# Two places for side units in each slot of an interleaved attention, and expert weights copied to a staging buffer before the matmul

## The diff under test

In attention B each slot gets two named places. TensorE runs the first unit, then the slot's transposes, weighing and projection, then the second unit; ScalarE empties the first unit in the same slot after the exponentials, and the second at the start of the next slot, after that slot's transposed probabilities. ScalarE moves the transposed probabilities three slots after their scores instead of two. On VectorE the query rotations have slots of their own, `combine` stands ahead of the peaks, and several short steps move by one or two slots.

In the experts the hardware loops are unrolled. VectorE copies the 128x512 weights of each block from `w13` into a ring of three staging buffers. The gate and up product takes the staged weights as the stationary operand and the turned rows as the moving one, in two halves of 128 columns, so that its result already lies transposed; the transpose of the activated block and its copy by ScalarE are gone. Each table load takes 8 registers instead of 16, in two alternating sets, and VectorE now has such loads too.

```diff
-    SLOTS_OF = {0: ["G1"], 1: ["T"], 3: ["M0", "P"], 4: ["M1"], 5: ["M2", "R0", "D"], 7: ["M3", "R1"], 8: ["R2", "M4"], 9: ["M5", "R3"],
-                11: ["X", "R4", "M6"], 12: ["L0", "M7", "R5"], 13: ["L1", "R6", "Rt"], 15: ["R7", "G0"]}
+    SLOTS_OF = {0: ("G1", "T"), 1: (None, "M0"), 2: (None, None), 3: ("P", "M1"), 4: ("R0", "M2"), 5: ("R1", "M3"), 6: ("R2", "D"), 7: ("R3", "M4"),
+                8: (None, "M5"), 9: ("R4", "M6"), 10: ("R5", "M7"), 11: ("R6", "X"), 12: ("R7", "L0"), 13: ("L1", None), 14: ("Rt", None), 15: ("G0", None)}
...
+    TURNS = {3: 0, 4: 1, 5: 2, 6: 3, 8: 4, 9: 5, 10: 6, 11: 7}
...
         # TensorE, attention B
-                    if (n := group_at(t, v)) is not None:
-                        weigh(n)
-                    if (n := head_at(t, v, 2)) is not None:
-                        turn(n)
-                    if (n := projections_at(t, v)) is not None:
-                        project(*n)
-                    for name, b in works(t, v):
-                        work(name, b)
+                    for second in range(2):
+                        if second:
+                            if (n := head_at(t, v, 2)) is not None:
+                                turn(n)
+                            if (n := group_at(t, v)) is not None:
+                                weigh(n)
+                            if (n := projections_at(t, v)) is not None:
+                                project(*n)
+                        name, b = work_at(t, v, second)
+                        if name:
+                            work(name, b)
...
         # ScalarE, attention B
+                    if (n := head_at(t, v, 3)) is not None:
+                        move_turned(n)
+                    name, b = work_at(t, v - 1, 1)
+                    if name:
+                        work(name, b)
+                    if v and (n := group_at(t, v - 1)) is not None:
+                        move_ctx(n)
+                    if (n := head_at(t, v, 0)) is not None:
+                        exponentials(n)
+                    name, b = work_at(t, v, 0)
+                    if name:
                         work(name, b)
...
         # TensorE, experts
-                for k in range(KD):
-                    last = nc.tensor.matmul(ps_g[:, s % 2, 0:2 * INNER], rows_t[:, s % 4, k],
-                                            g.w13[:, bass.ds(owner_of(s, 1), 1), k, :].rearrange("p o f -> p (o f)"), start=(k == 0), stop=(k == KD - 1))
+                for half in range(2):
+                    for k in range(KD):
+                        last = nc.tensor.matmul(ps_g[:, j % 2, half * P:(half + 1) * P],
+                                                stage[:, j % STAGES, k, half * INNER:(half + 1) * INNER],
+                                                rows_t[:, j % DEEP, k], start=(k == 0), stop=(k == KD - 1))
...
-                nc.tensor.transpose(ps_o[:, s % 2, D:D + P], act[:, s % 4], ident).then_inc(act_turned, 1)
...
-            pipeline(pe, BLOCKS, [(0, turn), (1, gate_up), (2, turn_act), (3, down)], RING, next_owners)
+            for t in range(BLOCKS + 2):
+                if t < BLOCKS:
+                    turn(t)
+                    if t % RING == 0:
+                        owners[t // RING] = table_lap(pe, g.owner, registers, t // RING, E - 1)
+                if 0 <= t - 1 < BLOCKS:
+                    gate_up(t - 1)
+                if t >= 2:
+                    down(t - 2)
...
         # VectorE, experts
+            def stage_weights(j, owner):
+                wait(dve, gu_ready, j - STAGES + 1)
+                nc.vector.tensor_copy(stage[:, j % STAGES].rearrange("p k f -> p (k f)"),
+                                      g.w13[:, bass.ds(owner, 1)].rearrange("p o k f -> p (o k f)")).then_inc(staged, 1)
...
+            for t in range(-1, BLOCKS + 2):
+                if t + 1 < BLOCKS:
+                    if (t + 1) % RING == 0:
+                        held = table_lap(dve, g.owner, registers, (t + 1) // RING, E - 1)
+                    stage_weights(t + 1, held[(t + 1) % RING])
+                if 0 <= t - 1 < BLOCKS:
+                    activate(t - 1)
+                if t >= 2:
+                    move_out(t - 2)
+                if 0 <= t < TILES + 3:
+                    relocate(t)
```

More of the change, by code:

```diff
@@ L108, in then @@
         self.eng.wait_ge(self.sem, self.i * self.per + self.k)
[L111 to L136, removed]
 class Memory:
@@ L1132, in behind, with work_at @@
         return BEHIND.get(name, -1)
-    order = [(t, name) for t in range(FIRST, LAST) for v in range(HB) for name in SLOTS_OF.get(v, ()) if 0 <= t - behind(name) < B]
+    order = [(t, name) for t in range(FIRST, LAST) for v in range(HB) for name in SLOTS_OF[v] if name and 0 <= t - behind(name) < B]
     bank_of = {(name, t - behind(name)): n % 2 for n, (t, name) in enumerate(order)}
     taken = {(name, t - behind(name)): n // 2 for n, (t, name) in enumerate(order)}
-    def works(t, v):
-        return [(name, t - behind(name)) for name in SLOTS_OF.get(v, ()) if 0 <= t - behind(name) < B]
+    def work_at(t, v, second):
+        t, v = (t, v) if v >= 0 else (t - 1, HB - 1)
+        name = SLOTS_OF[v][second]
+        return (name, t - behind(name)) if name and 0 <= t - behind(name) < B else (None, None)
     def head_at(t, v, lag):
@@ L1186, in attention_b @@
         norm_links, low_links, rope_links = m.sem("norm_links"), m.sem("low_links"), m.sem("rope_links")
-        ready = {name: m.sem(f"{name}_ready") for name in [n for names in SLOTS_OF.values() for n in names]}
+        ready = {name: m.sem(f"{name}_ready") for names in SLOTS_OF.values() for name in names if name}
         left = [m.sem("left_w0"), m.sem("left_w1")]
@@ L1240, in step @@
                             nc.gpsimd.tensor_tensor(inverse[:, c], means[:, c], g.minus_half[:].broadcast_to([P, 2]), ALU.pow).then_inc(inverse_ready, 1)
[L1241 to L1245, removed]
+                    if v >= 13 and 0 <= t + 3 < B:
+                        gather((t + 3) * 2, v - 13)
+                    if v == 0 and 0 <= t + 2 < B:
+                        gather((t + 2) * 2, 3)
+                    if 1 <= v < 5 and 0 <= t + 2 < B:
+                        gather((t + 2) * 2 + 1, v - 1)
+                    if v == 8 and 0 <= t - 1 < B:
                         router.layer_root(pool, t - 1)
-                    if v == 10 and 0 <= t - 1 < B:
+                    if v == 11 and 0 <= t - 1 < B:
                         router.rms_root(pool, t - 1)
@@ L1403, in step @@
                 for v in range(HB):
[L1404 to L1407, removed]
[L1408 to L1413 removed]
+                    if (n := head_at(t, v, 3)) is not None:
[6 more added lines that the diff above has]
+                    if (n := head_at(t, v, 0)) is not None:
+                        exponentials(n)
+                    name, b = work_at(t, v, 0)
+                    if name:
                         work(name, b)
                     if 0 <= t - 1 < B:
[L1416 removed]
+                        if v == 9:
                             router.make_h(act, t - 1, 0)
                             router.make_h(act, t - 1, 1)
[L1419 removed]
+                        if v == 10:
                             router.squares(act, t - 1, 0)
                             router.squares(act, t - 1, 1)
[L1422 to L1423 removed]
+                        if v in (12, 13):
+                            router.grow_x(act, t - 1, v - 12)
                     if v == 1 and 0 <= t - 2 < B:
@@ L1513, in step @@
                         shares(n)
[L1514 to L1520, removed]
                     if 0 <= t + 2 < B:
@@ L1525, in step @@
                             combine((t + 2) * 2 + 1, v - 5)
+                    if v == 7 and 0 <= t - 2 < B:
+                        router.add_shared(dve, t - 2, ps_w[:, bank_of["D", t - 2]], left[bank_of["D", t - 2]])
+                    if (n := head_at(t, v, 0)) is not None:
+                        peaks(n)
+                    if v in TURNS and 0 <= t + 1 < B:
+                        rotate(t + 1, TURNS[v])
+                    if v == 5 and 0 <= t - 1 < B:
+                        add(t - 1)
+                    if 0 <= t + 2 < B:
                         if v == 9:
@@ L1564, in _, with table_lap @@
             read(dve, ("D", B - 1))
-def load_table(eng, table, registers, lap, largest):
-    eng.load(registers, table[0:1, bass.ds(lap * RING, TABLE_PAD + RING)])
-    return [eng.snap(r, min_val=0, max_val=largest) for r in registers]
+def table_lap(eng, table, registers, lap, largest):
+    eng.load(registers[lap % 2], table[0:1, TABLE_PAD + lap * RING:TABLE_PAD + (lap + 1) * RING])
+    return [eng.snap(r, min_val=0, max_val=largest) for r in registers[lap % 2]]
 def ffn_experts(nc, g, tag, load_next, wait_next):
+    DEEP, STAGES, LAPS = 4, 3, BLOCKS // RING
     with ExitStack() as ctx:
         m = Memory(nc, ctx, tag + "_experts")
```

(100 more changed lines are left out.)

20 lines of the change are left out of this document (11 added, 9 removed).

## The program it belongs to

```python
x = x + attention_a(layernorm(x))        # 32 heads of 8, causal
x = x + ffn(layernorm(x))
x = x + attention_b(layernorm(x))        # 16 heads of 128, low-rank q and kv, not causal
x = x + ffn(layernorm(x))

def ffn(h):                              # 2048 tokens, 32 experts, top 4 of them
    n = rmsnorm(h) * norm_w
    weights, ids = top_k(softmax(n @ gate_w.T), 4)
    expert(e, r) = (silu(r @ w13[e][:, :128]) * (r @ w13[e][:, 128:])) @ w2[e]
    shared = (silu(n @ shared_gate_w) * (n @ shared_up_w)) @ shared_down_w
    return h + sum of the four experts' rows times their weights + shared
```

## Where the time went without the edit

| what | before |
|---|---|
| time, median of 3 runs | 1433.69 us (1433.51 to 1436.54) |
| time of the profiled execution, its span | 1441.33 us, 1439.6 us |
| PE, PEld busy over the span | 1105.6 us (77%), 779.4 us (54%) |
| DVE, ACT, POOL busy | 786.6 us (55%), 710.2 us (49%), 580.2 us (40%) |
| experts, DVE: product of silu and up (288 ns), output copy (423 ns) | 192 of each |
| experts, DVE: four steps of relocation, 284, 281, 279 and 153 ns | 16 of each in a stage |
| DVE maximum over 128x512 float32 in attention B | 685 ns, 128 of them |

### Its profile

How to read it: one execution, slowest core, us unless ns; L and a number is a source line. 1 busy time by engine, 2 the same in 40 slices (tenths; PEclk the granted TensorE clock), 3 DMA queues, 4 the chain that set the end, 5 groups by cost and what they waited for, 6 DMA issues and landing times. The chain is left out here.

```text
span 1439.6 us, 24183 instructions
## 1 busy us (share of the span) xinstructions
PE 1105.6 (77%) x6220; PEld 779.4 (54%) x6221; DVE 786.6 (55%) x2332; ACT 710.2 (49%) x2083; POOL 580.2 (40%) x709
## 2 busy tenths in 40 slices
PE   3577999998429989858989898888999359898300
PEld 2334555553227777635766666666777247777300
DVE  4455888873415333356677676776665344333333
ACT  3045777766214444336776767676677124444100
POOL 3023466667500000145555756665456310000376
PEclk8679999999659999969999999999999679999755
DMA  3766444522354444311001100110000234444344
GB/s 109 240 196 202 126 145 145 150 67 83 137 153 151 138 145 139 109 50 30 19 15 31 40 31 31 41 34 30 8 23 31 95 96 143 142 142 146 105 121 120
DMA packets 121039, 142.47 MB, mean 99 GB/s; under 512 B 14512, under 2 KB 110640, under 8 KB 119792
## 3 DMA queue, kind: packets, MB, share of 16 engines
q1 hardware_dynamic: 78192, 77.99, 18.3%
q0 software_dynamic: 12288, 33.57, 7.4%
q10 hardware_dynamic: 30464, 29.79, 6.5%
HBM read 76.02 MB, written 65.14 MB: 98 GB/s over the span
## 5 line engine op out<-in xcount | busy, mean ns | idle before, releaser
L1634 PE MATMUL f_experts_ps_g<-g_w,f_experts_rows_t 128*128 x768 | 203.4, 388 | 8.8 <-ACT f_experts_rows_t L1654 6.7
L1227 POOL TENSOR_SCALAR g_w<-g_w,b_share 128x256 f32<-128x256 f32 x128 | 137.8, 1076 | 119.7 <-DVE b_share L1495 117.3
L1677 DVE TENSOR_TENSOR f_experts_act<-f_experts_silu,f_experts_ps_g 128x128 f32<-128x128 f32 x192 | 55.3, 288 | 229.4 <-ACT f_experts_silu L1659 229.4
L974 DVE TENSOR_REDUCE a_row_max<-a_ps_m 128x2 bf16<-128x512 f32 (+1 forms) x192 | 129.6, 683 | 61.9 <-PE a_ps_m L747 60.5
L1220 POOL DMA_INDIRECT b_got<-results,g_slot_out x64 | 70.4, 1100 | 221.0 <-ACT b_weights_q_scale L1106 207.8
L1362 ACT ACTIVATE g_w<-b_ps_s,b_peak 128x256 f32<-128x256 f32 x256 | 119.5, 474 | 77.2 <-DVE b_peak L1502 76.9
L875 ACT ACTIVATE a_probs<-a_ps_s 128x512 f32<-128x512 f32 x192 | 113.9, 603 | 88.3 <-PE a_ps_s L715 87.9
L1728 POOL DMA_INDIRECT store_got<-results,g_slot_out x64 | 63.9, 999 | 212.1 <-PEq L1746 192.9
L1654 ACT COPY f_experts_rows_t<-f_experts_ps_t 128x256 f32<-128x256 f32 x192 | 71.4, 373 | 149.6 <-PE f_experts_ps_t L1627 115.6
L1634 PEld LDWEIGHTS f_experts_ps_g<-g_w,f_experts_rows_t 128*128 128x128 f32 x768 | 133.4, 194 | 21.7 <-issue 10.4
L1264 PE MATMUL b_ps_s<-b_k_t,b_weights_q_t 128*128 128x256 f32 x512 | 136.0, 389 | 1.2 <-ACT g_w L1362 1.2
(11 more groups left out here) (293 smaller groups left out, 2430.6 us busy)
## 6 DMA issues: line engine op xcount, KB each, us to landing
f_experts_rows<-slots_in SPq DMA_DIRECT2D x192, 128.0 KB, 2.1
results<-f_experts_res SPq DMA_DIRECT2D x192, 128.0 KB, 1.7
slots_in<-a_zeros ACTq DMA_DIRECT2D x8, 2048.0 KB, 8.7
g_w<-a_scratch SPq DMA_DIRECT2D x48, 192.0 KB
g_w<-in_w ACTq DMA_DIRECT2D x4, 2048.0 KB
g_w<-in_w SPq DMA_DIRECT2D x6, 1024.0 KB, 8.6
a_scratch<-a_parts_t SPq DMA_DIRECT2D x8, 512.0 KB, 3.2
a_k_t<-a_scratch SPq DMA_DIRECT2D x72, 32.0 KB
```

The costliest lines, as they stand in the source:

```text
L974: nc.vector.tensor_reduce(row_max[:, c, first:first + reps], ps_m[:, n % 2].rearrange("p (r s) -> p r s", s=(c + 1) * P), AX.X, ALU.max).t ...
L1227: nc.gpsimd.tensor_scalar(probs[:, n % PROBS, 0], probs[:, n % PROBS, 0], share[:, n % SMALL, 0:1], None, ALU.mult).then_inc(p_scaled, 1)
L1634: last = nc.tensor.matmul(ps_g[:, s % 2, 0:2 * INNER], rows_t[:, s % 4, k], g.w13[:, bass.ds(owner_of(s, 1), 1), k, :].rearrange("p o f -> ...
```

## Expected

The prediction took TensorE to bound both the experts and attention B. Its terms, -21 -19 +20 -16 = -36 us, gave 1398 us, between 1370 and 1432.

## On the chip

Run time went down by 6.1%.

The changed kernel takes 1347.24 us (median of 4 runs, 1346.96 to 1349.19) where the kernel before takes 1434.03 us: a ratio of 0.9394, 95% interval 0.9378 to 0.9411, 87 us less.

What follows compares the result with a forecast made beforehand.

Steps and rivals of the forecast that it cites:

- the side: Whole kernel: it would end faster, chance 0.84; within 0.2% 0.04; slower 0.12.
- Turning of the activated block gone: Experts: transposing the activated block on TensorE disappears, 0.11 us for each of 192 blocks, 21 us less.
- Heads of laps: Experts: 24 starts of eight-block laps cost 32 us; the loop goes but register loads stay, so 19 us less.
- Relocation: Experts, first 19 blocks of a stage: 1.0 us more VectorE work makes VectorE the bound; 20 us added for both stages.
- Attention B, 16 of 38 us idle: Attention B: spreading units over more slots and emptying them later removes part of the PSUM bank waits, 16 us less.
- Emptied later: Attention B: emptying units later, with spreading them over slots, counted toward the 16 us gain; no separate size.
- The way to end slower: Experts: eight narrow passes' weight loads not hidden, 0.2 us each instead of 0.108, +134 us, about 1530 us; slower overall 0.12.

## Afterwards

### Why the prediction was right about the side and wrong about the size

The forecast was 1398 us, 36 us faster; measured were 87, outside its range. The main cause of the outcome is the experts: with them alone changed the kernel went from 1433.6 to 1382.3 us (ratio 0.9634, 52 of the 87 us), because TensorE, which is full there, hardly stands still any more at every eighth block and does less in each. The other 35 us come from attention B: 26 from the new table, which never puts three units into a slot, with the steps that moved with it, 20 from VectorE's new order, less 12 that the new order of TensorE and ScalarE costs.

The side was right for the forecast's own reasons: TensorE was the bound in both places, its block got shorter and its waits fewer. The size failed at three steps. A loss of 20 us by relocation was added that did not come, the heads of laps gave about 34 us where 19 were taken, and attention B gave 35 where 16 were taken. The one gain that was forecast too large, the transpose, fell short by 5 us.

**Turning of the activated block gone, 21 us: right in kind, 16 us in size.** A block went from 1.63 to 1.55 us; 0.08 x 192 = 16. Eight passes with eight weight loads take 0.89 us, 0.02 more than four wide ones.

**Heads of laps (at every eighth block the next table goes into registers), "the loop goes but register loads stay, so I take 19 of it": too small.** The term took the idle gap of 1.34 us as the loss; by the distance between laps it was 1.59 us, about 36 us over the 22 inner heads, and about 2 us stay. With the laps only unrolled the lap fell by 0.48 us and the kernel by 10 us; with 8 registers in a load instead of 16 as well, in two alternating sets, the lap fell by another 0.72 us and the kernel by another 20. The loads do stay, but half as long, and behind the transposes instead of ahead of them; most heads of the changed kernel lose nothing, and that the place does this was read from its trace, not run alone.

The page "Runtime: NRT & Kernel Launch" of the Trainium skill (Instruction fetch mechanics) says that a taken branch can stall the fetch of instructions when its target is not among the pages held, and puts a register load, which it describes for HBM, at about 200 ns. The trace has 0.48 us a lap for the loop, which doesn't show that the fetch is its cause, and 0.72 / 8 = 0.09 us for a register of these loads from SBUF, the part of a load that could be seen on TensorE.

**Relocation (four short VectorE steps more in the first 19 blocks of a stage) makes VectorE the bound, 20 us lost: wrong.** Blocks with relocation take 1.55 us like the others; only at two heads of laps in each stage is more lost, 0.20 and 0.61 us, under 2 us in all. The term added durations: in one such block they sum to 1.97 us, but the starts are 1.55 us apart in all, since operations of 0.28 us start 0.20 us apart. And the copy takes 0.42 us, not the 0.69 us of a reduction of the same width.

The page "VectorE: DVE Perf Modes" of the Trainium skill (The perf-mode tier table) gives float32 copies within SBUF twice the rate of a reduction. The trace agrees in kind: 0.42 us for a copy of 128x512, 0.69 us for a reduction of as much, which here reads PSUM.

**Attention B, 16 of 38 us idle: too small, and the reason only half right.** TensorE's idle time in the heads was 40.5 us, near the forecast (a tenth of the 451 us of the heads would have been 45), and fell to 18.4; a further 12 us came from busy time, about 8 of them, as an estimate, by the mean granted clock, 1.00 instead of 0.98 (behind a wait of 2.10 us it had been 0.50); the forecast had no such term. Spreading the units worked: with the new table and all three engines' old order in a slot the kernel is 26 us faster than with the crowded one, and the waits of the third units, 21 us, are gone. That run also moved several short steps by one or two slots, so the 26 us are not shown to be the table's alone. "Emptied later", which the forecast counted among the gains, is part of a new order of TensorE and ScalarE that did the opposite: with that order put back the kernel takes 1335.04 us, 12 less than the changed kernel, and with it put onto the old table it lost 18 us. The largest wait there is TensorE's for transposed probabilities that ScalarE moves one slot later than before (25.9 us on the old table, 7.1 in the changed kernel); later emptying alone wasn't run. And the forecast passed over VectorE's order: a rotation of 1.40 us ahead of the peaks holds up the exponentials and every copy that ScalarE does behind them. With only that order put back, the combination of gathered rows included, the kernel lost 20 us on the new table, and with only that order changed it gained 14 on the old one.

**The way to end slower, weight loads at 0.2 us a pass: it didn't come.** The passes with loads start 0.11 us apart; passes of 64 columns, 0.161 us apart at a granted clock of 0.52, had spoken against it rightly.

### What to carry to other kernels

Measure what a repeated stretch loses by the distance between its starts, not by the idle gap, and take what an in-order engine needs from the starts of its operations too: durations that overlap add up to work that isn't there. Where units share two buffers and one engine empties them behind its main work, count units per slot first, and give that engine's input first: a step that nobody waits for must not stand ahead of one that everybody waits for. When a change has several orders in it, run each alone; here one of them, the new order of TensorE and ScalarE, cost 12 us inside a gain of 87.

### What the runs showed of the hardware

- Float32 matmul passes of 128 columns, each with a weight load of its own, start 0.11 us apart at full granted clock, against 0.22 us for 256 columns: narrow passes with twice the loads cost 0.02 us in 0.89.
- Loading 16 registers from an SBUF table at the head of a stretch showed as 0.85 us of idle TensorE; 8 registers less, in two alternating sets, gave back 0.72 us a lap. The removal of the hardware loop had given back 0.48 us a lap before that.
- VectorE operations of 0.28 us on 128x128 float32 started 0.20 us apart, so that six operations adding up to 1.97 us took 1.55 us.
- A wait of TensorE of 2.10 us was followed by a granted clock of 0.50, so that it cost about 1 us more in the next scores alone.
